# Layer 2 attention: query-key products of two heads issued in turn on two row groups, apart from the decay matmuls

**Profile.** The page is one execution under the profiler, slowest core; times in us unless marked ns, Lnnn a source line. Parts: engine busy times, 40 slices in busy tenths (PEclk is TensorE's granted clock), DMA queues, the critical chain, the costliest instruction groups (busy, mean ns, idle before and its releaser), DMA issues.

```text
span 870.8 us, 10811 instructions
## 1 busy us (share of the span) xinstructions
PE 651.9 (75%) x3605; PEld 428.6 (49%) x3605; DVE 545.5 (63%) x1219; ACT 373.1 (43%) x882; POOL 199.2 (23%) x199
## 2 busy tenths in 40 slices
PE   2655750069996776777898866989988789999898
PEld 1543320055663333336786752565666355555655
DVE  4577879738887866413437546566663567778643
ACT  4121359431115555423223213455555567767621
POOL 1111610018644534540002001132222201100000
PEclk8675685589998888855555558899999999999999
DMA  9300000000000000000000000000000000000000
GB/s 339 151 0 1 0 0 0 0 0 1 1 1 1 0 0 0 1 0 1 0 0 0 1 0 1 0 2 1 1 1 2 0 2 1 1 2 1 1 13 36
DMA packets 2781, 12.27 MB, mean 14 GB/s; under 512 B 432, under 2 KB 560, under 8 KB 2608
## 3 DMA queue, kind: packets, MB, share of 16 engines
q1 hardware_dynamic: 2736, 11.69, 3.5%
HBM read 10.64 MB, written 1.05 MB: 13 GB/s over the span
## 4 chain that ended last, share of the span: by engine, by line
PE 47%; DVE 20%; issue 20%; POOL 6%; ACT 4%; DMA 1%; SPq 0%; DVEq 0%; POOLq 0%; ACTq 0%
PE bank L1768 4%; PE bank L1499 3%; PE bank L1514 3%; PE bank L719 3%; PE bank L892 2%; POOL area L1035 2%; PE bank L885 2%; PE bank L1859 2%; PE bank L1815 2%; PE bank L1848 2%; PE bank L1830 2%; PE bank L307 2%; PE bank L731 2%; POOL area L1039 2%; PE bank L2137 1%
## 5 line engine op out<-in xcount | busy, mean ns | idle before, releaser
L293 POOL TENSOR_TENSOR rstd<-var,minus_half 128x4 f32<-128x4 f32 x28 | 29.3, 1045 | 352.4 <-DVE var L246 352.4
L1990 ACT ACTIVATE area<-bank,area 128x128 f32<-128x128 f32 x256 | 74.2, 402 | 5.9 <-DVE area L2044 5.9
L2044 DVE TENSOR_REDUCE area<-bank 128x4 f32<-128x512 f32 x64 | 41.1, 684 | 32.2 <-PE bank L2137 32.2
L731 PE MATMUL bank<-area 128*128 128x128 f32 x96 | 14.7, 327 | 54.7 <-DVE area L696 54.7
L307 PE MATMUL bank<-pack,xn 128*128 128x128 f32 x112 | 23.5, 348 | 39.6 <-DVE xn L263 25.3
L1755 POOL TENSOR_TENSOR area<-area 128x512 f32<-128x512 f32 x32 | 32.6, 1041 | 72.4 <-DVE area L1676 72.4
L1602 ACT ACTIVATE area<-bank,area 128x128 f32<-128x128 f32 x128 | 36.3, 376 | 28.8 <-DVE area L1685 28.8
L319 DVE SCALAR_TENSOR_TENSOR x_all<-bank,tg,x_all 128x512 f32<-128x512 f32 (+1 forms) x20 | 15.0, 749 | 47.5 <-PE bank L1217 24.0
L731 PEld LDWEIGHTS bank<-area 128*128 128x128 f32 x96 | 14.3, 241 | 55.7 <-DVE area L696 55.7
L2146 PE MATMUL bank<-pack,area 128*128 128x128 f32 x256 | 37.1, 282 | 5.8 <-ACT area L1998 5.1
L307 PEld LDWEIGHTS bank<-pack,xn 128*128 128x128 f32 x112 | 16.4, 178 | 49.9 <-issue 23.2
(11 more groups left out here) (327 smaller groups left out, 1661.6 us busy)
## 6 DMA issues: line engine op xcount, KB each, us to landing
pack<-in_pack SPq DMA_DIRECT2D x1, 4309.5 KB, 22.7
out<-x_all SPq DMA_DIRECT2D x4, 256.0 KB, 2.3
x_all<-in_x SPq DMA_DIRECT2D x1, 768.0 KB, 7.9
area<-in_cell SPq DMA_DIRECT2D x1, 768.0 KB, 9.3
area<-in_seq SPq DMA_DIRECT2D x1, 768.0 KB, 10.5
ctxT<-in_ctxT SPq DMA_DIRECT2D x1, 768.0 KB, 11.4
ctx<-in_ctx SPq DMA_DIRECT2D x1, 768.0 KB, 12.7
pack<-in_pack SPq DMA_DIRECT2D x1, 576.0 KB, 13.0
```

The lines of the kernel that those rows point to most:

```text
L731: last = pe.matmul(by4(1 + k)[:, b, :], q[:, c, b * 128:b * 128 + 128], f_wT[:, 6 + c, :], start=(c == 0), stop=(c == C0 - 1))
L1990: last = act.activation(c_p[:, m % 4, g, :], by4(4 + m % 4)[:, g, :], ACT.Exp, bias=c_nmax[:, m % 4, g:g + 1])
L2044: dve.tensor_reduce(c_nmax[:, m % 4, :], by4(4 + m % 4), AX_X, ALU.max, negate=True).then_inc(l3a_max, 1)
```

**Old kernel.**

- median of 3 runs: 872.13 us (871.16 to 873.1)
- profiled execution: 872.58 us
- its span in the trace: 870.8 us
- granted TensorE clock, mean over the span: 0.81
- PE busy: 651.9 us (75%), 3605 instructions
- DVE busy: 545.5 us (63%)
- ACT busy: 373.1 us (43%)
- POOL busy: 199.2 us (23%)

**Computes.**

```python
logfg_mat = cs - swapaxes(cs_shift, -2, -1)          # running sums of log sigmoid(forget gate)
logfg_mat = where(ltr, logfg_mat, -inf)
log_D = logfg_mat + swapaxes(ig, -2, -1)
max_log_D = max(log_D, axis=-1, keepdims=True)
D = exp(log_D - max_log_D)
qk = einsum('bhsd,bhtd->bhst', qh, kh / sqrt(DH))
C = qk * D
normaliser = maximum(abs(sum(C, axis=-1, keepdims=True)), exp(-max_log_D))
h = einsum('bhst,bhtd->bhsd', C / (normaliser + EPS), vh)
...
```

**Modification.**

`products` is split. `decays(i, h)` holds the five matmuls of a decay; its wait for h >= 2 is now on ScalarE's exponential of the earlier contents of the bank (`l2a_d`) where it was on DVE's product (`l2a_c`). `products(i, pair)` issues the query-key products of two heads, sequence by sequence, one head after the other, on the row groups of 32 of the two heads and into banks 6 and 7. `values(i, h)` holds the four matmuls with the values. The order in `heads` is written out: products of heads 0 and 1 ahead of the wait for `m_nM`, decays 0, 1, 2, values 0, decay 3, values 1, products of heads 2 and 3, `ahead`, values 2 and 3. The other engines' programs are the same.

```diff
-            def products(i, h):
+            def decays(i, h):
 
                 if h >= 2:
-                    pe.wait_ge(l2a_c, i * H4 + h - 1)
+                    pe.wait_ge(l2a_d, i * H4 + h - 1)
                 pe.matmul(by4(4 + h % 2), identb[:, :], m_future.unsqueeze(1).to_broadcast([128, GB, S]),
                           start=True, stop=False)
                 for b in range(GB):
                     mm = pe.matmul(by4(4 + h % 2)[:, b, :], onehot[:, b * H4 + h, :], m_nM, start=False, stop=(b == GB - 1))
                 mm.then_inc(l2a_bias_psum, 1)
-                rows = slice(h * DH32, (h + 1) * DH32)
+
+            def products(i, pair):
+
+                if pair:
+                    pe.wait_ge(l2a_c, i * H4 + 2)
                 for b in range(GB):
-                    mm = pe.matmul(by4(6 + h % 2)[:, b, :], m_kT[rows, b, :], xnT[rows, b, :], start=True, stop=True)
-                mm.then_inc(l2a_qk_psum, 1)
+                    for h in (2 * pair, 2 * pair + 1):
+                        rows = slice(h * DH32, (h + 1) * DH32)
+                        mm = pe.matmul(by4(6 + h % 2)[:, b, :], m_kT[rows, b, :], xnT[rows, b, :], start=True, stop=True)
+                        if b == GB - 1:
+                            mm.then_inc(l2a_qk_psum, 1)
+
+            def values(i, h):
+                pe.wait_ge(l2a_c, i * H4 + h + 1)
...
             def heads(i, last_turn):
-                pe.wait_ge(l2a_nM, i + 1)
                 pe.wait_ge(l2a_v, i + 1)
                 products(i, 0)
...
+                pe.wait_ge(l2a_nM, i + 1)
+                decays(i, 0)
+                decays(i, 1)
+                decays(i, 2)
+                values(i, 0)
+                decays(i, 3)
+                values(i, 1)
+                products(i, 1)
+                if not last_turn:
+                    ahead(i + 1)
+                values(i, 2)
+                values(i, 3)
```

More of the change, by code:

```diff
@@ L1496, in products @@
                 mm.then_inc(l2a_bias_psum, 1)
-                rows = slice(h * DH32, (h + 1) * DH32)
+            def products(i, pair):
+                if pair:
+                    pe.wait_ge(l2a_c, i * H4 + 2)
                 for b in range(GB):
-                    mm = pe.matmul(by4(6 + h % 2)[:, b, :], m_kT[rows, b, :], xnT[rows, b, :], start=True, stop=True)
-                mm.then_inc(l2a_qk_psum, 1)
+                    for h in (2 * pair, 2 * pair + 1):
[5 more added lines that the diff above has]
+                pe.wait_ge(l2a_c, i * H4 + h + 1)
+                for b in range(GB):
+                    at = (b % 2 * H4 + h) * (DH32 + 1)
+                    mm = pe.matmul(bank[1 + b // 2][:, at:at + DH32 + 1], m_c[:, h % 2, b * S:(b + 1) * S],
+                                   m_v[:, b * H4 + h, :], start=True, stop=True)
+                mm.then_inc(l2a_hv if h < H4 - 1 else y_ready, 1)
             def heads(i, last_turn):
-                pe.wait_ge(l2a_nM, i + 1)
                 pe.wait_ge(l2a_v, i + 1)
                 products(i, 0)
[L1506 to L1516, removed]
+                pe.wait_ge(l2a_nM, i + 1)
[10 more added lines that the diff above has]
+                values(i, 3)
             begun(pe, L2A, 0)
```

**Predicted.** PE at half clock was taken to bound the layer 2 attention, query-key products costing most. Gains of 2.6 + 2.6 + 0.6 + 3.6 = 9.4 us took 872.58 to 863.2; 0.45 lower for the median gave 862.7 us, range 858 to 868.

**After the run.** The edit saved 1.1% of the run time.

The changed kernel took 861.75 us (median of 4 runs, 860.37 to 863.69), the kernel before 871.64 beside it; the ratio is 0.9888 with a 95% interval of 0.986 to 0.9916, so some 10 us less. The profiled execution of the changed kernel took 860.83 us, its span 859.0.

A forecast was written before the change was run, and what follows sets the result against it.

The forecast's parts named there:

- the walk through the turn: Layer 2 attention, group 1's turn, timed from its first decay before the change (432.50 us, zero): transposes at 12.73, not 15.33.
- The pace: Query-key products on two alternating row groups: a start every 118 ns instead of 236, a pair 2.0 us instead of 4.0.
- rival of part of the overlap: Query-key products overlap only partly, say 160 ns a matmul: 5.1 us gained, 867 us; chance 9%.
- My 236: Query-key products before the change, at the half clock: 236 ns from start to start, from (2.07 − 0.416)/7.
- values, decay 3, values: PE after values(0) starts at 4.3 us: 1.85 + 0.86 + 1.85 us, up to the products of heads 2 and 3 at 8.87.
- groups 0 and 1: First two turns of the layer 2 attention loop: transposes at 12.73 us instead of 15.33, 2.6 us gained in each.
- the last group's surplus: Last turn, without `ahead`: DVE was to take over at 15.48 us instead of 19.06, a gain of 3.6 us.
- Group 2: The turn where GpSimd's 4.37 us memset delays DVE's apply: transposes at 15.5 us instead of 16.09, gain 0.6 us.
- Sum: Layer 2 attention, all four turns: 2.6 + 2.6 + 0.6 + 3.6 = 9.4 us gained.
- Rival of no overlap: Query-key products stay at 236 ns at the half clock, a pair 3.9 us: 2.8 us slower, 874.9 us; chance 7%.
- Rival of the clock: TensorE's granted clock rises from 0.50 inside the layer 2 attention: 7 us more gained, 856 us; chance 7%.
- Rival of another wait: A DVE or ACT pass badly placed in the walk eats the whole gain: no difference; chance 4%.

The follow-up runs named there:

- apply first: The changed kernel with VectorE's apply of the norm ahead of scaled(2) in the loop's turns, not in the last group; 857.05 us, 0.9865 of the kernel before.
- same rows: The changed kernel with both heads of a pair taken from the first head's 32 rows; 870.66 us, 0.9996 of the kernel before.
- head by head: The changed kernel with a pair's products issued as four sequences of one head, then four of the other; 864.11 us, 0.99 of the kernel before.

**Why the prediction was right, point by point.**

The forecast was 862.7 us against 861.75, the walk through the turn held at each station to 0.35 us, and the limit named in it (head 2's products, then scaled(2), then the apply) is what the trace shows; "apply first" confirms it, since taking the apply out of that chain shortens turn 0 by 2.0 us. Station by station in group 1's turn, forecast and measured from zero: first decay 1.1 and 1.13; first exponential 2.17 and 2.20 (it starts at 430.44); decay 2 at 3.35 and 3.40; values 0 at 4.3 and 4.22; second pair 8.87 and 8.54; scaled(2) 10.96 and 10.75; transposes 12.73 and 12.52; the turn 26.2 and 25.94.

- *The pace.* I took 118 ns between 118 and 236. In the terms of the sum a pair was to cost 2.0 us and it took 2.08 to the last result, so the rival of part of the overlap falls as well. The halving that the rows showed at the full clock, on groups of 64 rows, came out at the half clock on groups of 32 too. My 236 was too high for one head: it spread the longer first matmul over all of them, and the steady distance is 213. The picture of one stream at 118 ns was not right in detail, either: there are two streams of 213 ns side by side. So head 2's last product came 2.07 us into the pair, where 13 × 0.118 + 0.416 = 1.95 stands in the sum, and scaled(2) at 8.54 + 2.07 + 0.14 = 10.75. This cost 0.12 us a turn and offset part of the next item; that the two errors met is luck.
- *values, decay 3, values* was the term that was mis-sized, 1.85 + 0.86 + 1.85 = 4.56 where 8.54 − 4.22 = 4.32 was measured. The chain's pieces of values and decay, 1.85 + 0.86 = 2.71, had in them the passage from a decay to the 32-row products: in the timelines, from start to start, decay 2 took 441.13 − 440.16 = 0.97 us ahead of products in the kernel before, and decay 3 takes 434.99 − 434.16 = 0.83 ahead of values now. That is 0.14 of the 0.24; values 1, at 436.78 − 434.99 = 1.79 where 1.85 stood, is another 0.06. With values 0 starting 0.08 earlier, and less the 0.12 above, this is most of what groups 0 and 1 gained more (2.88 and 2.83, not 2.6) and of the last group's surplus (3.94, not 3.6).
- *Group 2* gained 0.43, not 0.6: scaled(1) started at 5.65, not 5.45, since it waits 0.19 for the pass before it, so the power ended and the memset began 0.18 later.
- *Sum.* Layer 10.1 us, forecast 9.4. The rest of the 0.95 us between forecast and median is smaller than the spread of the runs.
- *Rival of no overlap* was made into a kernel ("same rows"): no slower than before (0.9996), and in the layer 0.6 us longer where 2.8 were priced. The price held only behind the memset (group 2 1.27 us longer, 1.3 priced); groups 0 and 1 became 0.12 and 0.15 longer, not 0.8, and the last group 0.96 shorter, not 0.1. In group 1 scaled(2) came 13.75 us into the turn, not 14.4: 0.3 of that is the 236, and 0.24 the mis-sized term above.
- *Rival of the clock*: granted 0.50 in every window of the layer, as before, so this rival did not come about. *Rival of another wait*: the new wait on the exponential is 0.38 us (0.45 forecast), and it is cheaper than the old one (1.18).
- *The bottleneck passes on.* PE's busy time fell 4.4 us a turn, and the turn by 2.83; the rest is waits, above all the 1.90 us before the transposes. The Trainium skill warns ("TensorEngine Tiling (Array Packing)", Performance Considerations, PSUM Bottleneck) that tiling doesn't speed up what empties PSUM. The trace agrees in part: scaled(2), which reads the products' bank, still takes 0.69 us, but the apply behind it (1.11) doesn't read PSUM, and in group 0 moving the apply was enough to end the wait.

**What to carry to other kernels.**

Where matmuls use 32 rows of the array, issue two heads in turn on two row groups: here, into two banks, the pair cost what one cost, at the half clock as well. Then look for what stands behind the first result on the next engine's queue; here 6.4 of the 16.5 us that the layer gave in the end came only with two moves on other engines, and a memset that had cost 0.75 us cost 3.1. Read the gain of a reordering from the turns of the loop in the trace, which repeat here to 0.1 us, rather than from medians alone. And before a kernel is taken to show what an order gives by itself, see what else it holds: the one with the same rows also put head 3's products between head 2's.

**What the runs showed that I had not expected.**

Issued head by head, the two heads still overlapped: 3.09 us for sixteen, where one head takes 2.07 and two on the same rows 3.78. So the second head's stream began 3.09 − 2.07 = 1.02 us after the first's, 0.63 before the last matmul of the first head started (0.578 − 0.416 + 7 × 0.213 = 1.65). The starts of the single matmuls in the trace agree: head 3's first starts 1.02 us after head 2's first, and head 2's last three at 1.23, 1.44 and 1.66. The windows in the head-by-head trace count the matmuls under way at the beginning, the middle and the end:

```profile
439.50:439.60 0.10, 0.10 (x1) 0.10 (x2) 0.50 0.00 0
440.70:440.80 0.10, 0.10 (x5) 0.10 (x4) 0.50 0.00 0
441.70:441.80 0.10, 0.10 (x3) 0.10 (x2) 0.50 0.00 0
```

Matmuls of the second row group thus start while three of the first, earlier in the program, have not. The Trainium skill ("TensorE: Matmul & The Clock Gate", Part 3) states that matmuls start and end strictly in program order, and are not reordered; the measurement differs, for matmuls on different row groups, and decides. How far the engine looks ahead was not tried.
